# Edge attention with mask digits inside the spreading product and one-hots read back from device memory

### Which function is being tuned?

```python
# second network, one message per edge
x = jnp.concatenate([h[src], h[dst], edge_attr], axis=-1)
x = jax.nn.gelu(x @ mW1 + mb1)
x = jax.nn.gelu(x @ mW2 + mb2)
msgs = x @ mW3 + mb3
agg = jax.ops.segment_sum(msgs, dst, num_segments=h.shape[0])

# third network, twice; N = 3125, D = 128, H = 4 heads of HD = 32, NEG = 0.2
xl = (h @ Wl + bl).reshape(N, H, HD)
xr = (h @ Wr + br).reshape(N, H, HD)
e = jax.nn.leaky_relu(xl[src] + xr[dst], NEG)
score = jnp.einsum('ehd,hd->eh', e, att)
m = jax.ops.segment_max(score, dst, num_segments=N)
ex = jnp.exp(score - m[dst])
den = jax.ops.segment_sum(ex, dst, num_segments=N)
alpha = ex / (den[dst] + 1e-16)
out = jax.ops.segment_sum(alpha[:, :, None] * xl[src], dst, num_segments=N)
```

### Which lines change?

- Attention, mask: the mask is no longer added by VectorE. Each target number is written as 14 flags (seven binary digits, each against 0 and 1), which stand beside the three bfloat16 parts of the scores; a fixed matrix `sel` adds up the parts and subtracts 2^100 for each digit that differs. One 512-column product for each head replaces four of 128 columns, and VectorE takes the maxima with two reductions of two heads each.
- Attention, leaky relu: it becomes 0.8 relu(e) plus a linear term 0.2 e. The linear term of the source is computed once per node and comes with the gathered row, which grows from 128 to 132 elements; the target's linear term is left out, since it is the same for all edges of a node. ScalarE's scaled copy and VectorE's maximum give way to one relu on ScalarE.
- One-hots: the MLP pass stores `hot` (256 KB a group) and `hott` (128 KB a group) to device memory, and both attention passes load them. The MLP pass also computes the 14 flags of each edge, with three more VectorE operations a group.
- The maximum of a group is used two groups later than it is found; before it was one. Padding slots point at a row of zeros (the record's source field is set to NODES) in place of row 0.
- Small: `mask_tables` builds `sel` once, `gatv2_tables` prepares each layer's weights, and buffers are moved.

The core of the diff; most removed lines, which stand above, are left out.

```diff
...
+                    def keep(i, r):
+                        n = RING * i + r
+                        at = bass.ds(n, 1)
+                        sp.wait_ge(hot_ready, n + 1)
+                        sp.dma_start(hots[at, :, :].rearrange("a p f -> (a p) f"), hot[r][:, :, :].rearrange("p q n -> p (q n)")) \
+                            .then_inc(hot_out[r], 16)
+                        sp.wait_ge(hott_ready, n + 1)
+                        sp.sem_inc(begun, 1)
+                        sp.dma_start(hotts[at, :, :].rearrange("a p f -> (a p) f"), hott[r % 4][:, :]).then_inc(hott_out[r % 4], 16)
...
+                            wait(ve, hot_out[r], 16 * i)
                             one_hot(ve, c, hot[r], fg).then_inc(hot_ready, 1)
+                            wait(ve, bits_ready, fg - 1)
+                            ve.tensor_tensor(digit[fk][:, :, :], c.dli[:, bass.ds(fg, 1), :].rearrange("p a q -> p (a q)").unsqueeze(2)
+                                             .to_broadcast([P, TG, MASK]), c.shift[:, :].unsqueeze(1).to_broadcast([P, TG, MASK]),
+                                             ALU.arith_shift_right).then_inc(shifted, 1)
                             ve.wait_ge(featt_ready, fg + 1)
                             wait(ve, sum1, fg - 1)
                             ve.tensor_copy(featt[fk][:, :], ps_featt[0:EF, :]).then_inc(featt_out, 1)
+                            ve.wait_ge(shifted, fg + 1)
+                            ve.tensor_scalar(digit[fk][:, :, :], digit[fk][:, :, :], 257, None, ALU.bitwise_and).then_inc(masked, 1)
...
+                        if first:
+                            ve.wait_ge(masked, fg + 1)
+                            ve.tensor_tensor(c.bits[:, bass.ds(fg, 1), :].rearrange("p a (q i) -> p (a q) i", i=MASK), digit[fk][:, :, :],
+                                             c.want[:, :].unsqueeze(1).to_broadcast([P, TG, MASK]), ALU.not_equal).then_inc(bits_ready, 1)
...
+                            wait(act, hott_out[r % 4], 16 * (2 * i + r // 4))
+                            act.activation(hott[r % 4][:, :], dist[:, :], ACT.Relu, bias=c.ones[0:BN, 0:1], scale=-1.0) \
...
+TW = D + HEADS
+MASK = 14
+CUT = PARTS * HEADS + MASK
...
+def mask_tables(nc, c):
...
+                    g.iota(c.shift[:, :].rearrange("p (a i) -> p a i", a=2), [[0, 2], [1, MASK // 2]], base=0,
+                           channel_multiplier=0).then_inc(consts, 1)
+                    g.iota(c.want[:, :].rearrange("p (a i) -> p a i", a=2), [[1, 2], [0, MASK // 2]], base=0,
+                           channel_multiplier=0).then_inc(consts, 1)
...
+                    for m in range(PARTS):
+                        units = turned_sel[:, m * HEADS:m * HEADS + HEADS * 33].rearrange("p (h j) -> p h j", j=33)
+                        step(ve.memset(units[:, :, 0:1], 1.0))
...
+                    step(ve.tensor_tensor(digit[:, :], index[:, :].to_broadcast([P, MASK]), c.shift[:, :], ALU.arith_shift_right))
+                    step(ve.tensor_scalar(digit[:, :], digit[:, :], 1, None, ALU.bitwise_and))
+                    step(ve.tensor_tensor(far[:, :], digit[:, :], c.want[:, :], ALU.is_equal))
+                    slots = turned_sel[:, 0:HEADS * 32].rearrange("p (h j) -> p h j", j=32)
+                    ve.tensor_scalar(slots[:, :, PARTS * HEADS:CUT], far[:, :].unsqueeze(1).to_broadcast([P, HEADS, MASK]),
+                                     -BIG, None, ALU.mult).then_inc(built, 1)
+                    step(ve.tensor_copy(c.dli[:, :, :], c.dlo[:, :, :]))
...
+                    ve.tensor_copy(c.sel[0:CUT, :, :], ps[0:CUT, :, :]).then_inc(kept, 1)
...
+                        ins = pe.transpose(ps[:, h, :], turned_sel[:, h * 32:h * 32 + P], c.identb[:, :])
...
+def gatv2_tables(nc, c, w, brow, bias, att8, weights):
...
+                    pe.transpose(pw[:, :], w[:, 0:D], c.ident[:, :]).then_inc(w_turned, 1)
+                    pe.wait_ge(scaled, 2 * HEADS)
+                    pe.matmul(pr[:, :], blc[:, 0:1].to_broadcast([D, P]), att2[:, :], start=True, stop=True)
+                    pe.wait_ge(w_out, 1)
+                    pe.matmul(pa[:, :], wt[:, :], att2[:, :], start=True, stop=True).then_inc(wa, 1)
...
+                    for h in range(HEADS):
+                        part = slice(h * HD, (h + 1) * HD)
+                        ve.tensor_scalar(att2[part, h:h + 1], attc[part, :], 0.2, None, ALU.mult).then_inc(scaled, 1)
+                        ve.tensor_scalar(att8[part, h:h + 1], attc[part, :], 0.8, None, ALU.mult).then_inc(scaled, 1)
+                    ve.wait_ge(w_turned, 1)
+                    ve.tensor_copy(wt[:, :], pw[:, :]).then_inc(w_out, 1)
+                    ve.wait_ge(wa, 1)
+                    ve.tensor_copy(w[:, D:TW], pa[:, :]).then_inc(wa_out, 1)
+                    ve.tensor_copy(brow[:, D:TW], pr[:, :]).then_inc(wa_out, 1)
...
+def gatv2_pass(nc, c, table, hots, hotts, att8):
...
+                    def load(i, r):
+                        n = RING * i + r
+                        wait(sp, at_edges, n - RING + 1)
+                        at = bass.ds(n, 1)
+                        sp.dma_start(hott[r][:, :], hotts[at, :, :].rearrange("a p f -> (a p) f")).then_inc(hott_in[r], 16)
+                        wait(sp, agg_done, n - RING + 1)
+                        sp.sem_inc(begun, 1)
+                        sp.dma_start(hot[r][:, :, :].rearrange("p q n -> p (q n)"), hots[at, :, :].rearrange("a p f -> (a p) f")) \
+                            .then_inc(hot_in[r], 16)
...
+                        sums, weights, _, maxima, score = stages
                         if sums:
...
+                            ve.tensor_tensor(val[uk][:, :, 0:HD].rearrange("p (q h) f -> p q h f", q=TG),
+                                             rows[ur][:, :, 0:D].rearrange("p q (h f) -> p q h f", h=HEADS),
+                                             val[uk][:, :, HD:HW].rearrange("p (q h) f -> p q h f", q=TG)
+                                             .to_broadcast([P, TG, HEADS, HD]), ALU.mult).then_inc(val_ready, 1)
                         if weights:
                             wi, wr, _ = weights
+                            wg, wk = RING * wi + wr, wr % 2
                             ve.wait_ge(at_edges, wg + 1)
+                            wait(ve, t_ready, wg)
                             ve.tensor_reduce(there[:, :].rearrange("p (q h) -> p q h", q=TG),
+                                             ps_node.rearrange("p (q m h) -> p q h m", q=TG, m=PARTS),
                                              AX.X, ALU.add).then_inc(summed, 1)
                             ve.wait_ge(summed, wg + 1)
+                            wait(ve, p_ready, wg - 1)
+                            ve.tensor_tensor(t[wk][:, :], sc[wr][:, 0:SC], there[:, :], ALU.subtract).then_inc(t_ready, 1)
+                        if sums:
+                            ve.wait_ge(fade_ready, u + 1)
+                            wait(ve, acc_done, u)
+                            ve.tensor_tensor(faded[:, :, :], heads.rearrange("p a (h f) -> p (a h) f", h=HEADS),
+                                             fade[ur % FADES][:, :].unsqueeze(2).to_broadcast([BN, HEADS, HW]), ALU.mult) \
+                                .then_inc(faded_ok, 1)
+                        if maxima:
...
+                            for half in range(2):
+                                ve.wait_ge(topped, 2 * mg + half + 1)
+                                ve.tensor_reduce(gtop[:, 2 * half:2 * half + 2], ps_top[:, 2 * half:2 * half + 2, :], AX.X, ALU.max) \
+                                    .then_inc(reduced, 1)
+                            ve.wait_ge(reduced, 2 * mg + 2)
+                            wait(ve, st_done, mg)
+                            ve.tensor_tensor(new, top, gtop[:, :], ALU.max).then_inc(newtop, 1)
                         if score:
                             si, sr, _ = score
                             sg = RING * si + sr
+                            ve.wait_ge(scored, sg + 1)
+                            ve.tensor_tensor(sc[sr][:, 0:SC].rearrange("p (q h) -> p q h", q=TG),
+                                             ps_sc.rearrange("p (q h) -> p q h", q=TG), rows[sr][:, :, D:TW], ALU.add).then_inc(sc_in, 1)
                         if maxima:
                             ve.wait_ge(newtop, mg + 1)
+                            wait(ve, fade_ready, mg - 1)
+                            ve.tensor_tensor(drop[mk][:, :], top, new, ALU.subtract).then_inc(drop_ready, 1)
+                        cut = cut_at(stages)
+                        if cut:
...
+                            ve.tensor_copy(hi, slots).then_inc(hi_out, 1)
                         if maxima:
+                            ve.wait_ge(drop_ready, mg + 1)
+                            ve.tensor_scalar(top, new, 1.0, None, ALU.mult).then_inc(st_done, 1)
+                        if cut:
                             ve.wait_ge(hi_out, n + 1)
```

(109 more changed lines are left out.)

428 lines of the change are left out of this document (176 added, 252 removed).

### Where does the old version spend its time?

How to read it: one execution, slowest core, us unless ns; L and a number is a source line. 1 busy time by engine, 2 the same in 40 slices (tenths; PEclk the granted TensorE clock), 3 DMA queues, 4 the chain that set the end, 5 groups by cost and what they waited for, 6 DMA issues and landing times. The chain is left out here.

```text
span 10113.2 us, 181359 instructions
## 1 busy us (share of the span) xinstructions
PE 6567.1 (65%) x53418; PEld 5436.2 (54%) x53419; DVE 5534.1 (55%) x16787; ACT 3776.1 (37%) x8465; POOL 3894.9 (39%) x3723
## 2 busy tenths in 40 slices
PE   2222226555578758888884777777756777777766
PEld 1111114554578646666663666666645666666666
DVE  7434426875567743333334666666665666666622
ACT  1000001566568634434343343343433444444411
POOL 2666622666100015555532444444414444444300
PEclk9999998766799879999986888888877888888878
DMA  3111130222324312222230111111121111111244
GB/s 146 43 43 43 44 138 26 87 93 93 109 105 144 131 58 59 59 57 59 57 37 25 29 30 29 29 30 28 29 22 30 29 29 30 30 30 29 27 164 170
DMA packets 472949, 619.52 MB, mean 61 GB/s; under 512 B 283561, under 2 KB 381654, under 8 KB 453588
## 3 DMA queue, kind: packets, MB, share of 16 engines
q1 hardware_dynamic: 362948, 414.53, 12.4%
q0 software_dynamic: 109568, 200.53, 9.0%
HBM read 468.42 MB, written 146.37 MB: 61 GB/s over the span
## 5 line engine op out<-in xcount | busy, mean ns | idle before, releaser
L974 POOL DMA_INDIRECT rows<-source_table,idxb x2640 | 2519.2, 954 | 4074.0 <-ACT idxb L989 1888.6
L1613 DVE CUSTOM_DVE_ANT_0 junk<-pen,ps_top 128x512 f32<-128x512 f32 x1760 | 1141.8, 684 | 302.1 <-PE ps_top L1769 217.6
L1769 PE MATMUL ps_top<-srow,sel 128*128 128x128 bf16 x7040 | 649.0, 233 | 491.1 <-ACT srow L1673 281.7
L360 POOL DMA_INDIRECT records<-recb,idxb x784 | 774.0, 987 | 460.5 <-issue 451.4
L771 PE MATMUL ps_cells<-hot 128*128 128x128 bf16 x4608 | 556.0, 272 | 421.7 <-ACT ps_cells L788 266.8
L1769 PEld LDWEIGHTS ps_top<-srow,sel 128*128 128x128 bf16 x7040 | 465.6, 107 | 600.7 <-issue 371.2
L1732 PEld LDWEIGHTS ps_e<-ident,rows 128*128 128x128 f32 x3520 | 655.6, 261 | 111.2 <-issue 56.5
L771 PEld LDWEIGHTS ps_cells<-hot 128*128 128x128 bf16 x4608 | 426.6, 124 | 471.9 <-issue 462.3
L1791 PE MATMUL ps_sc<-att,lr 128*128 128x4 f32 x3520 | 504.6, 267 | 255.2 <-DVE lr L1600 166.5
L388 PE MATMUL ps_g<-hott 64*128 64x128 bf16 x784 | 100.9, 307 | 872.5 <-ACT hott L404 805.5
L1791 PEld LDWEIGHTS ps_sc<-att,lr 128*128 128x128 f32 x3520 | 484.0, 213 | 315.5 <-DVE lr L1600 201.2
(11 more groups left out here) (311 smaller groups left out, 15379.7 us busy)
## 6 DMA issues: line engine op xcount, KB each, us to landing
logs<-log_counts SPq DMA_DIRECT2D x75, 1600.0 KB
wt<-edge_weights SPq DMA_DIRECT2D x50, 1600.0 KB
rows<-source_table,idxb POOLq DMA_INDIRECT x2640
edge_weights<-both SPq DMA_DIRECT2D x125, 320.0 KB, 2.8
log_counts<-none SPq DMA_DIRECT2D x125, 320.0 KB, 2.2
records<-blank SPq DMA_DIRECT2D x16, 1870.0 KB
feat<-records SPq DMA_DIRECT2D x220, 128.0 KB
rb<-records SPq DMA_DIRECT2D x6, 4352.0 KB
```

The source lines that it names most:

```text
L360: g.indirect_dma_start(out=recs[:, :], out_offset=bass.IndirectOffsetOnAxis(ap=idxb[k][:, t:t + 1], axis=0), in_=recb[k][:, t, :], in_offs ...
L974: g.indirect_dma_start(out=rows[r][:, k, :], out_offset=None, in_=table, in_offset=bass.IndirectOffsetOnAxis(ap=idxb[r][:, k:k + 1], axis= ...
L1613: ve.tensor_tensor_reduce(out=junk[h % 2][:, :], in0=pen[mk][:, :], in1=ps_top[h % 2][:, :], scale=1.0, scalar=-BIG, op0=ALU.add, op1=ALU.max,
L1769: ins = pe.matmul(ps_top[h % 2][:, q * P:(q + 1) * P], sel[:, q * HEADS + h, :], srow[:, :], start=True, stop=True)
```

### What were the times without the change?

| | before |
|---|---|
| median of three executions | 10113.05 us |
| the profiled execution, its own time | 10115.23 us |
| span of its profile | 10113.2 us |
| TensorE busy (matmul) | 6567.1 us, 65% |
| VectorE busy | 5534.1 us, 55% |
| ScalarE busy | 3776.1 us, 37% |
| GpSimd busy | 3894.9 us, 39% |
| DMA, mean over the span | 61 GB/s |

### What happened to the run time?

Run time went down by 6.8%.

The kernel with the change takes 9427.41 us (median of eight, 9396.48 to 9461.69) against 10112.88 us: ratio 0.932, interval 0.930 to 0.934, 685 us faster. Its profiled execution took 9400.02 us, span 9398.3 us.

What follows compares the result with a forecast made beforehand. No engine is full; the chain between engines in each step sets the pace. 10113 us, less 480 in two attention passes, plus 50 for MLP pass and tables, gives 9683; predicted 9680 us, range 9390 to 9920.

Steps and rivals of the forecast that it cites:

- shorter chain: Attention passes: shorter waits between engines in each step, 1.1 us less per group, -480 us over two passes of 220 groups.
- the pause at each loop turn: Attention passes: VectorE's wait of "issue" before "val", 90.6 us in the 1000 us window, was said to stay.
- the spreading of targets: Attention passes, TensorE: this work goes away, 65.9/109 = 0.6 us per group.
- The leaky relu's 0.69 us of VectorE: Attention passes: the change takes the leaky-relu maximum from VectorE, 75.0/109 = 0.69 us per group.
- The maxima gain little: Attention passes, VectorE: two reductions of 1024 elements take about what four maxima of 684 ns took.
- Four wide products: Attention passes, TensorE: they cost about what the sixteen narrow ones did, 161.8/109 = 1.5 us per group.
- ScalarE's work fell by half: Attention passes: ScalarE loses over half of its work, which shortens the copies in the chain.
- The terms for the MLP pass: MLP pass: stores of 384 KB a group and three VectorE operations fit beside its work, for some +30 us.
- the tables (+20 us): Building the tables was said to cost +20 us.
- The rival: Score spreading behind the targets' products, late loads and gathers: +0.3 us a group in all passes, about 10330 us; slower: 0.06.

### Why was the prediction right, and where it erred?

The forecast was faster, 9680 us with a range of 9390 to 9920; measured were 9427 us. The direction and the place (the attention passes) were right, and so was the main mechanism, a shorter chain between engines with less waiting. The size was 250 us short, near the lower end of the range. The step that failed is the pause at each loop turn, which was said to stay: it was halved, since VectorE's loop was no longer fetched anew, and that is worth 150 to 240 us. Had the fetch stayed, the kernel would have ended at some 9580 to 9670 us (an estimate, 9427 plus those), near the forecast; but part of that nearness would be luck, for the leaky relu was counted as a gain and is none.

The main cause of the 685 us, as far as it divides:

- **The one-hots read back from device memory: 365 us.** With that alone, in the otherwise old attention pass, the kernel took 9753 us against 10118; with both kernels' loops shifted by a few unused memsets, so that one pass of each did not fetch its code anew, it took 9750 us against 10159, 410 us less. VectorE's work did not change (1313 us a pass); its wait for the products behind "there" (each edge's copy of its target's maximum) fell from 307 to 28 us a pass. TensorE no longer spreads targets (65.9 us in a window of 109 groups) or turns one-hots (52.2 us), and ScalarE no longer works three 512-column operations for them; which of these held up "there" was not tested apart.
- **VectorE's loop code no longer fetched at each turn: 75 to 120 us a pass, 150 to 240 us for two.** The kernel before with only memsets added ahead of its loops, which ended the fetch in one pass of two, had a ratio of 0.9929 (0.9908 to 0.995), 74 us for one pass. In three kernels with the one-hots read back the same code cost 107 to 122 us more in the pass that fetched (1672 and 1784 us, 1639 and 1761, 1783 and 1890). These figures are rough: where both passes fetch they differ by 4 to 27 us all the same (1738 and 1734 us, 2053 and 2029, 1835 and 1862).
- **The rest is 80 to 170 us, and it is not the work taken off VectorE in the leaky relu and the mask.** From readback alone to the kernel with relu and mask back (9753 to 9522 us, by the ratios 218 us) one pass's fetch of 112 goes too; some 105 us stay for the remaining differences together: fewer small VectorE operations, double buffers, wide products, later maxima. Of these, single reversals showed that the later maxima (9442 us) and the wide products (9399 us) gain nothing, so I lay it to the small operations and buffers, which was not tested alone. From 9522 to 9427, where relu and mask move off VectorE, are 95 us, no more than the fetch that ends in the second pass. The passes that do not fetch say the same. From the first gather to the last sum they take 1676 and 1685 us in the changed kernel, 1632 and 1636 with the relu back, 1643 with the mask back (on a chip where the kernel before took 1.2% longer), and 1674 with both back. What the move of the mask gave is the end of the fetch: with the mask alone put back both passes fetch again, 135 and 136 packets.

Point by point:

- A shorter chain was put at 1.1 us less per group. Measured were (2053 - 1676)/220 = 1.71 and (2029 - 1685)/220 = 1.56 us. Less the end of the fetch, which is 0.34 to 0.55 us of a group (150 to 240 us over 440), about 1.1 to 1.3 us are left, so this term was nearly right as a sum, though not in its parts: the readback alone gave 365/440 = 0.83 us, the leaky relu nothing. From TensorE only the spreading of targets was counted, 0.6 us a group; the turning of the one-hots, 52.2/109 = 0.48 us, goes as well.
- "The pause at each loop turn stays" was wrong, and it is the term that made the forecast too slow: 168.4 us a pass became 88.8. About half of it was the fetching of VectorE's code; what the other half is, no run shows.
- The leaky relu's 0.69 us of VectorE was counted as a gain. Leaving it out does shorten the short steps (6.30 to 5.83 us), but put back alone it made the kernel 101 us faster, 9326 us. With it back TensorE's clock falls less often: 44 times in the first pass against 68, each time for about 7 us, and the granted clock is 0.90 against 0.85. One such fall, in windows of 2 us of the changed kernel:

```profile
5826.00:5828.00 2.00, 2.00 (x19) 2.00 (x18) 2.00 (x2) 0.00 (x0) 1.04 (x2) 1.00 0.08 19
5828.00:5830.00 2.00, 1.12 (x14) 0.96 (x13) 1.78 (x11) 0.32 (x2) 1.70 (x2) 1.00 0.55 111
5830.00:5832.00 2.00, 1.20 (x10) 0.49 (x8) 0.20 (x1) 0.59 (x1) 1.39 (x3) 0.96 0.55 187
5832.00:5834.00 2.00, 1.51 (x4) 0.29 (x2) 0.00 (x0) 0.00 (x0) 1.54 (x2) 0.50 0.27 68
5834.00:5836.00 2.00, 0.00 (x0) 0.00 (x0) 0.68 (x3) 0.23 (x1) 0.94 (x1) 0.50 0.27 66
5836.00:5838.00 2.00, 0.66 (x3) 0.66 (x4) 1.34 (x2) 0.73 (x2) 0.00 (x0) 0.50 0.01 2
```

  TensorE was partly idle from 5828 on, and the granted clock went from 1.00 to 0.50. Then TensorE had no product for 3.8 us (5833.5 to 5837.3): its next one waited for ScalarE's relu, and the relu and "there" both started late, "there" 4.5 us after the recorded start of the product that it needs. That step took 10.9 us. That the relu's gain is lost in such steps agrees with the clocks and with the wait for "there" (174 against 55 us a pass). It is not a matter of short steps alone: the kernel before, with steps of 9.1 us, had the lowest clock (0.82). What brings the falls, and whether the late release or the fall comes first, was not isolated.
- "The maxima gain little" was right: two reductions take 2.36 us, four fused maxima took about 2.45 us of VectorE's time. That the mask in the product would matter through the length of the loop's code (373 instructions to 254) was not seen. With the mask put back the kernel took 9538 us, +111 us; shifted so that one pass did not fetch, it had a ratio of 0.9256, not above the changed kernel's 0.932.
- Four wide products were said to cost TensorE what sixteen narrow ones did, 1.5 us a group. They cost less, 152.3/134 = 1.14 us, but splitting them again left the time as it was (9399 us).
- ScalarE's work fell by half, as said (812 to 398 us a pass). The terms for the MLP pass (+30 us) and the tables (+20 us) were too high: the first attention gather begins at 5444.6 us, before at 5436.5. In six other kernels with the same MLP pass, on chips where the kernel before took 10118 and 10101 us, it begins between 5442 and 5467 us, so the two terms are 6 to 31 us together.
- The rival, spreading products late behind the target's products and loads late, did not come: VectorE waited 118.9 us a pass for the spread scores, before 125.2, and with all waits before the maxima 178 us against 160, or 0.1 us a group. TensorE waited for no one-hot's load in the pass.

### What carries over to other kernels?

Look at what one engine waits for once per loop turn with no releaser, and at the packets of the instruction queue in that stage: a loop fetched anew cost 75 to 120 us in 27 turns here, and dropping instructions (135 packets of the first pass to 8, with the mask off VectorE) or moving the loop's start (134 to 9) ended it. An operation taken off an engine is worth what the whole step gains, and not its own time; try each part alone, for one part here cost 101 us inside a change that gained 685. Loading what other engines rebuild in each pass paid 365 us here, though those engines were not full (TensorE busy 1538 and ScalarE 813 of 2070 us): the wait for "there" fell from 307 to 28 us a pass.

### What did the runs show that was not expected?

- A loop of VectorE of 372 to 387 instructions was fetched anew at each turn in 10 of 14 passes measured (134 to 137 packets of q14 in a pass); the four that were not (7 to 10 packets) all began at instruction 2816 of the built program. Loops of 254 and 268 instructions never were (5 to 9 packets). The place of the loop matters beside its length, as the shifted kernels show: the same code was not fetched from 2816 and was from 3584 or 3840. Which places are free of the fetch stays open.
- By the profile's records TensorE's products released their waiters late: VectorE waited for "there" as "remote" 91 times in a pass of the kernel before, 2.1 us each, with the matmuls' recorded ends past. With the one-hots loaded into the otherwise old pass this was 17.7 us in place of 193.5, but in the changed kernel, which turns none either, it is 122.2 us (43 times). Its cause stays open.
